# Two attention heads in the two row halves of TensorE, keys as differences, exponentials over two banks

## The diff under test

The two heads of a pair lie in the two row halves (64 partitions each) of one q and one k tensor. A step S takes a tile of head 0 and the tile of head 1 that lies LAG = 4 behind it, so a layer has 68 steps, of which 60 hold two tiles. A tile's scores are three matmuls over 64 rows, issued alternately for the two heads, and a fourth with the shift in the first two tiles of every eight. The keys of later tiles are stored as the difference from the keys two tiles back, and the scores of a bank go on accumulating. ScalarE takes each exponential of a step over two banks at once. Maxima go in groups of one matmul for each head, with one reduction over both banks. One product bank is left in place of two, and its evictions on ScalarE come behind both exponentials of a step. The copies of q and k by DMA go.

```diff
+LAG = 4
+QK_STEPS = {2: 2, 0: 4, 3: 6, 1: 8}
+V_STEPS = {(1, 0): 12, (1, 1): 14, (2, 0): 28, (2, 1): 30, (3, 0): 44, (3, 1): 50}
-        q_a = sb("q_a", [P, 2, 2, N], F16)
-        q_b = sb("q_b", [P, 2, 2, N], F16)
-        k_a = sb("k_a", [P, 2, 2, N], F16)
-        k_b = sb("k_b", [P, 2, 2, N], F16)
+        q_hi = sb("q_hi", [P, 2, N], F16)
+        q_lo = sb("q_lo", [P, 2, N], F16)
+        k_hi = sb("k_hi", [P, 2, N], F16)
+        k_lo = sb("k_lo", [P, 2, N], F16)
+        k_step = sb("k_step", [P, 2, N], F16)
+        k_f32 = sb("k_f32", [P, N], F32)
+        k_gap = sb("k_gap", [P, COLS], F32)
-        s_bank = [bank("s_bank0"), bank("s_bank1")]
-        o_bank = [bank("o_bank0"), bank("o_bank1")]
-        m_bank = [bank("m_bank0"), bank("m_bank1"), o_bank[1]]
-        g_bank = [bank("g_bank0"), bank("g_bank1")]
+        s_bank = [two_banks("s_bank0"), two_banks("s_bank1")]
+        m_bank = two_banks("m_bank")
+        o_bank, g_bank = bank("o_bank"), bank("g_bank")
...
+            def passes(L, S, h):
+                ...
+                first = mt < 2
+                high = (k_hi if first else k_step)[rows, st, keys]
+                three = [(high, qh, first), (high, ql, False), (k_lo[rows, st, keys], qh, False)]
+                return three + ([(k_shift[rows, :], q_shift[rows, :], False)] if first else [])
-                pe.matmul(s[:, :], k_a[:, st, h, keys], q_a[:, st, h, half_cols(nh)], start=True, stop=False)
-                pe.matmul(s[:, :], k_b[:, st, h, keys], q_b[:, st, h, half_cols(nh)], start=False, stop=True)\
-                    .then_inc(s_made, 1)
+                if S >= 2:
+                    pe.wait_ge(p_made, L * STEPS + S - 1)
+                of_head = {h: passes(L, S, h) for h in heads_at(S)}
+                for k in range(max(len(those) for those in of_head.values())):
+                    for h, those in of_head.items():
+                        ...
+                        last = pe.matmul(s_of[S % 2][h], those[k][0], those[k][1], start=those[k][2], stop=(k == len(those) - 1),
+                                         skip_group_check=True)
+                last.then_inc(s_made, 1)
...
+                for b, (h, u, i) in group:
+                    ...
+                    last = pe.matmul(m_of[b], q_hi[own(h), p % 2, nt * P:(nt + 1) * P], k_hi[own(h), p % 2, half_cols(mh)],
+                                     start=True, stop=True)
+                last.then_inc(max_made, 1)
...
-                act.activation(p_f32[:, j % RING, half_cols(T % 2)], s[:, :], ACT.Exp, scale=EXP_SCALE)
-                act.activation(p_hi[:, u % 2, T % MT, :], s[:, :], ACT.Exp, scale=EXP_SCALE).then_inc(p_made, 1)
+                if len(heads) == 2:
+                    source, whole = s_bank[S % 2][:, :, :], p_f32[:, r, :].rearrange("p (h n) -> p h n", h=2)
+                    ...
+                act.activation(whole, source, ACT.Exp, scale=EXP_SCALE)
+                act.activation(high, source, ACT.Exp, scale=EXP_SCALE).then_inc(p_made, 1)
+                for it in late:
+                    evict(of_layer(L, it))
...
+            def split_keys(L, p, nh):
+                ...
+                subtract(k_gap[:, 0:size], k_f32[:, late], k_f32[:, early_cols])
+                subtract(k_step[:, st, late], k_f32[:, late], k_f32[:, early_cols])
+                dve.wait_ge(k_split, base + (2 if nh else 3))
+                subtract(k_lo[:, st, late], k_gap[:, 0:size], k_step[:, st, late])
```

More of the change, by code:

```diff
@@ L116, in build_program @@
         for p in range(PAIRS):
+            if p:
+                items += [("turn", L, p - 1, 0)]
             if p < PAIRS - 1:
-                items += [("qk", L, p + 1, k) for k in range(4)]
+                items += [("qk", L, p + 1, b) for b in sorted(QK_STEPS, key=QK_STEPS.get)]
             else:
@@ L121, in build_program @@
             if p:
-                items += [("turn", L, p - 1, half) for half in range(NH)]
+                items += [("turn", L, p - 1, 1)]
             if p < PAIRS - 1:
@@ L126, in build_program, with keys_of @@
     INDEX = {item: n for n, item in enumerate(items)}
+    def keys_of(item):
+        return item[0] == "qk" and item[3] >= 2
+    LOWFREE = {item: n for n, item in enumerate(i for i in items if not keys_of(i))}
+    IN_G = [i for i in items if not (i[0] == "turn" and i[2:] == (PAIRS - 1, 0))]
     PROJ_INDEX = {it: n for n, it in enumerate(PROJ_ORDER)}
@@ L149, in build_program @@
[L149 to L202, removed]
-        if p < PAIRS - 1:
[L205 to L210, removed]
@@ L212, in build_program, with heads_at, place @@
-    SIDE = [side_slots(p) for p in range(PAIRS)]
+    def heads_at(S):
+        return [h for h in range(2) if 0 <= S - LAG * h < TILES]
+    def place(S, h):
+        return MT * h + (S - LAG * h) % MT
+    RESTS_OF = {}
+    for S in range(STEPS):
+        for h in heads_at(S):
+            RESTS_OF[S, h] = len(RESTS_OF) + 1
+    POOL_RESTS = len(RESTS_OF) - 2
+    OPEN_GROUPS = [((i % 2, (0, 0, i)),) for i in range(MT)]
+    EARLY_GROUPS = [((0, (1, 0, i)), (1, (1, 0, i + 1))) for i in (0, 2)]
@@ new lines, in build_program @@
+    step_groups = {S: [] for S in range(STEPS)}
+    for S in range(2):
+        step_groups[S].append(((0, (1, 0, 4 + 2 * S)), (1, (1, 0, 5 + 2 * S))))
+    for S in range(2, 6):
+        step_groups[S].append(((0, (0, 1, 2 * S - 4)), (1, (0, 1, 2 * S - 3))))
+    for S in range(4, 6):
+        step_groups[S].append(((0, (1, 1, 2 * S - 8)), (1, (1, 1, 2 * S - 7))))
+    for S in range(6, 8 * 7 + 2):
+        group = []
+        if S < 8 * 7 - 2:
+            group.append((0, (0, 2 + (S - 6) // MT, (S - 6) % MT)))
+        group.append((1, (1, 1, S - 2)) if S < 10 else (1, (1, 2 + (S - 10) // MT, (S - 10) % MT)))
+        step_groups[S].append(tuple(group))
@@ new lines, in build_program @@
+    groups = []
+    for L in range(LAYERS):
+        groups += [(L, g) for g in OPEN_GROUPS + EARLY_GROUPS + [g for S in range(STEPS) for g in step_groups[S]]]
+    READ_INDEX = {g: n for n, g in enumerate(groups)}
+    GROUPS = len(groups) // LAYERS
+    assert sorted(at for _, g in groups[:GROUPS] for _, at in g) == [(h, n, i) for h in range(2) for n in range(2 * PAIRS) for i in range(MT)]
+    GROUP_WAIT, held_by = [], {}
+    for n, (L, g) in enumerate(groups):
+        GROUP_WAIT.append(max((held_by[b] + 1 for b, _ in g if b in held_by), default=None))
+        held_by.update({b: n for b, _ in g})
@@ new lines, in build_program @@
+    SHIFT_AT = {2 + 4 * j: ((0, (j + 1) // 2) if j % 2 else (1, j // 2)) for j in range(UNITS - 1)}
+    SHIFTS = {(0, 0): 0, **{at: n + 1 for n, at in enumerate(SHIFT_AT.values())}}
+    DIVIDE_AT = {10 + 4 * u: u for u in range(UNITS - 2)}
+    DIVIDE_AT[66] = UNITS - 2
+    SUMS = {S: (2 * (S - 7), 2 * (S - 7) + 1) for S in range(7, 63)}
+    SUMS.update(LATE_SUMS)
+    assert [z for S in sorted(SUMS) for z in SUMS[S]] + list(CLOSE_SUMS) == list(range(UNITS * MT))
+    PRE, POST = {S: [] for S in range(STEPS)}, {S: [] for S in range(STEPS)}
@@ new lines, in build_program, with deal_item @@
+    EVICT = {S: [] for S in range(STEPS)}
+    EVICT_LATE = {S: [] for S in range(STEPS)}
+    def deal_item(it, size, S):
+        POST[S].append((it, 0, size // 2))
+        PRE[S + 1].append((it, size // 2, size))
+        EVICT_LATE[S + 1].append(it)
+    for p in range(PAIRS - 1):
+        for b, S in QK_STEPS.items():
+            deal_item(("qk", p + 1, b), 3 * CT, 2 * MT * p + S)
+    for (p, half), S in V_STEPS.items():
+        deal_item(("v", p, half), 4 * 3 * CT, S)
+    for (p, half), S in TURN_STEPS.items():
+        POST[S].append((("turn", p, half), 0, 1))
+        if p < PAIRS - 1:
+            EVICT[S + 1].append(("turn", p, half))
@@ L214, in of_layer @@
+    for it, (first, last) in zip(HELD, HELD_STEPS):
+        for S, (k0, k1) in spread(3 * (CT - 1), first, last).items():
+            POST[S].append((("held", *it), k0, k1))
     def of_layer(L, it):
@@ L554, in _ @@
             pool.engine_nop().then_inc(means_filled, 1)
-            clear_first_q(0)
             step(pool.memset(minus_half[:, :], -0.5))
+            step(pool.memset(k_shift[:, :], 0.0))
+            step(pool.memset(q_shift[:, :], 0.0))
+            for h in range(2):
+                step(pool.memset(k_shift[h * HALF:h * HALF + 1, :], SHIFT_UNIT))
             for st in range(2):
-                for h in range(2):
-                    r = shift_row(h)
-                    step(pool.memset(k_b[own(1 - h), st, h, :], 0.0))
-                    step(pool.memset(k_b[r:r + 1, st, h, :], SHIFT_UNIT))
-                    step(pool.memset(q_b[own(1 - h), st, h, :], 0.0))
                 step(pool.memset(v[:, st, :, :, HALF:HALF + 1], 1.0))
@@ L692, in project @@
                 for k in range(k0, k1):
-                    last = pe.matmul(o[:, :], *terms[k], start=(k == 0), stop=(k == len(terms) - 1))
```

(191 more changed lines are left out.)

536 lines of the change are left out of this document (186 added, 350 removed).

## What the kernel has to compute

```python
def _L0_conv_ref(x, w_qkv, w_proj, gamma, beta):
    qkv = jnp.einsum('oc,bcn->bon', w_qkv, xf).reshape(B, 3, nh, hd, N)
    q, k, v = (qkv[:, 0], qkv[:, 1], qkv[:, 2])
    attn = jnp.einsum('bhdn,bhdm->bhnm', q, k) * scale
    attn = jax.nn.softmax(attn, axis=-1)
    out = jnp.einsum('bhnm,bhdm->bhdn', attn, v)
    out = jnp.einsum('oc,bcn->bon', w_proj, out.reshape(B, C, N))
    ...                                    # group norm over 8 groups
    return normed + x

def _L1_conv_ref(x, norm_w, norm_b, qkv_w, qkv_b, proj_w, proj_b):
    h = group_norm(x, norm_w, norm_b)
    ...                                    # the same attention, with biases
    return x + conv1x1(h, proj_w, proj_b)
```

## Baseline

| what | value |
|---|---|
| median of 3 runs | 485.08 us (484.96 to 485.49) |
| the profiled execution's own time | 485.26 us |
| its span, slowest core | 483.7 us |
| granted clock of the cores | 0.999 to 1.0 |
| TensorE busy | 460.8 us (95%) |
| ScalarE busy | 383.9 us (79%) |
| GpSimd busy | 327.5 us (68%) |
| VectorE busy | 324.5 us (67%) |
| exponentials of layer 0 | begin at 30.8 us, the last half-row eviction behind them at 224.1 us |
| exponentials of layer 1 | 274.0 us to 464.5 us |

### One profiled run, no edit

How to read it: one execution, slowest core, us unless ns; L and a number is a source line. 1 busy time by engine, 2 the same in 40 slices (tenths; PEclk the granted TensorE clock), 3 DMA queues, 4 the chain that set the end, 5 groups by cost and what they waited for, 6 DMA issues and landing times.

```text
span 483.7 us, 15032 instructions; the slowest of 8 cores (482.1 to 483.7 us)
## 1 busy us (share of the span) xinstructions
PE 460.8 (95%) x5387; PEld 288.5 (60%) x5387; DVE 324.5 (67%) x606; ACT 383.9 (79%) x720; POOL 327.5 (68%) x296
## 2 busy tenths in 40 slices
PE   7899999999999999999988899999999999999997
PEld 4454666567655666556564446765676566665564
DVE  3888685787569857825689876957674688573034
ACT  4967788899988998996648677988988889979830
POOL 7665678578966897994013655884788658979910
DMA  7910150010000400200000101200100002000004
GB/s 193 302 31 11 31 137 2 23 23 3 3 7 19 132 2 4 67 3 3 1 1 14 27 7 26 66 2 19 28 3 2 3 22 68 2 4 2 1 24 152
DMA packets 10999, 17.78 MB, mean 37 GB/s; under 512 B 1456, under 2 KB 6064, under 8 KB 10928
## 3 DMA queue, kind: packets, MB, share of 16 engines
q1 hardware_dynamic: 10928, 16.83, 12.9%
HBM read 10.50 MB, written 2.10 MB: 26 GB/s over the span
## 4 chain that ended last, share of the span: by engine, by line
PE 76%; ACT 9%; issue 6%; DVE 4%; DMA 2%; SPq 1%; POOL 1%; ACTq 0%; DVEq 0%; POOLq 0%
PE g_bank L662 18%; PE s_bank L739 11%; PE s_bank L740 10%; PE m_bank L678 7%; PE o_bank L758 5%; PE o_bank L759 5%; PE o_bank L760 5%; PE g_bank L693 3%; ACT p_f L1047 3%; ACT p_hi L1048 3%; PE o_bank L678 3%; PE s_bank L693 2%; DMA x_f<-x 2%; PE m_bank L693 2%; PE g_bank L713 1%
## 5 line engine op out<-in xcount | busy, mean ns | idle before, releaser
L571 POOL TENSOR_TENSOR p_lo<-p_f,p_hi 128x512 f16<-128x512 f32 x252 | 294.0, 1185 | 85.9 <-ACT p_hi L1048 84.5
L1047 ACT ACTIVATE p_f<-s_bank 128x512 f32<-128x512 f32 x256 | 154.4, 603 | 44.9 <-PE s_bank L740 41.1
L1048 ACT ACTIVATE p_hi<-s_bank 128x512 f16<-128x512 f32 x256 | 154.6, 604 | 0.0
L1173 DVE TENSOR_REDUCE maxes<-m_bank 128x1 f32<-128x512 f32 x182 | 121.5, 685 | 29.5 <-PE m_bank L678 28.2
L739 PE MATMUL s_bank<-q_a,k_a 128*128 128x512 f16 x256 | 97.0, 379 | 7.7 <-ACT p_hi L1048 3.1
L759 PE MATMUL o_bank<-v,p_hi 128*128 128x64 f16 x960 | 99.4, 193 | 0.5 <-issue 0.5
L758 PE MATMUL o_bank<-v,p_hi 128*128 128x65 f16 x960 | 99.4, 194 | 0.4 <-DVE o_pair L1194 0.4
L760 PE MATMUL o_bank<-v,p_lo 128*128 128x65 f16 x960 | 99.0, 193 | 0.0
L740 PE MATMUL s_bank<-q_b,k_b 128*128 128x512 f16 x256 | 96.8, 378 | 0.0
L758 PEld LDWEIGHTS o_bank<-v,p_hi 128*128 128x128 f16 x960 | 88.5, 97 | 8.7 <-issue 1.4
L759 PEld LDWEIGHTS o_bank<-v,p_hi 128*128 128x128 f16 x960 | 88.0, 99 | 8.1 <-issue 0.7
(11 more groups left out here) (245 smaller groups left out, 748.6 us busy)
## 6 DMA issues: line engine op xcount, KB each, us to landing
w_in<-w_qkv SPq DMA_DIRECT2D x5, 768.0 KB, 8.1
x_f<-x SPq DMA_DIRECT2D x8, 256.0 KB, 8.1
proj_in<-w_proj SPq DMA_DIRECT2D x4, 512.0 KB, 6.2
k_b<-k_a SPq DMA_DIRECT2D x16, 128.0 KB, 2.3
q_a<-q_a SPq DMA_DIRECT2D x14, 128.0 KB, 2.3
out<-y SPq DMA_DIRECT2D x7, 256.0 KB, 2.8
y<-w_qkv SPq DMA_DIRECT2D x2, 768.0 KB, 12.7
w_in<-w_qkv SPq DMA_DIRECT2D x4, 192.0 KB, 5.6
```

The costliest lines, as they stand in the source:

```text
L571: pool.tensor_tensor(p_lo[:, u % 2, mt, :], p_f32[:, T // 2 % RING, half_cols(T % 2)], p_hi[:, u % 2, mt, :], ALU.subtract).then_inc(p_res ...
L1047: act.activation(p_f32[:, j % RING, half_cols(T % 2)], s[:, :], ACT.Exp, scale=EXP_SCALE)
L1048: act.activation(p_hi[:, u % 2, T % MT, :], s[:, :], ACT.Exp, scale=EXP_SCALE).then_inc(p_made, 1)
L1173: dve.tensor_reduce(maxes[:, h, mh, nt:nt + 1], m[:, :], AX.X, ALU.max).then_inc(max_read, 1)
```

## Timing with the edit

Change in run time: +8.8%.

The changed kernel takes 527.83 us (527.01 to 528.87) against 485.02 us, a ratio of 1.088 (95% interval 1.086 to 1.091). The forecast was 466 us.

A forecast was written before the change was run, and what follows sets the result against it. TensorE was taken to bound attention, with GpSimd holding steps without products; gains of 11 and 8 us in the layers and about 1 us in the openings gave 485.1 - 20 = 465 us, 466 with jitter, range 450 to 484.

The forecast's parts named there:

- the sum: Whole kernel: 11 and 8 us gained in the two layers' attention, about 1 us in the openings, 485.1 - 20 = 465 us.
- TensorE bounds the attention stage of each layer.: Attention, kernel before: TensorE is busy 187.45 of 193.30 us in the first layer, 185.65 of 190.50 us in the second.
- The halves share the array.: Attention scores and maxima: matmuls in the two row halves run together, an assumption given nine in ten.
- The rival named in the forecast: Attention scores: halves run in turn, 89 us a layer instead of 55, kernel about 553 us; chance of slower 0.18.
- TensorE therefore loses some 17 us of 190 a layer, the rest of its work being unchanged.: Attention, TensorE: scores fall from 55 to 51 us a layer, and fewer maxima issues save 13 us.
- the 34 us that the forecast gives to pairing: Attention of both layers: TensorE's time saved by paired scores and maxima, some 17 us a layer.
- the key splits cost time: about 1 us gained: Openings: dropped DMA copies and half-height evictions save time, key splits cost some, about 1 us gained in all.
- Steps at 3.0 us with products and 2.4 us without: Attention steps: TensorE sets 3.0 us with key, query or value products; GpSimd's two subtractions set 2.4 us without.
- Some jitter from the single product bank: Whole kernel: jitter from keeping one product bank lifts the forecast from 465 to 466 us.
- A clock that stays full: Attention: TensorE was at a full clock in the kernel before, and the new matmuls were priced at 0.215 us.

## Afterwards

### Why the prediction was wrong

Forecast were 466 us, a gain of 19; measured were 527.8 us, a loss of 43, outside the range of 450 to 484.

**The main cause of the outcome is two costs that the sum left out: TensorE's changes between 64-row and 128-row matmuls, and the key splits on VectorE (the subtractions that make the keys' differences and rests), in the path of TensorE's maxima.** With every 64-row matmul put back on 128 rows and one of every two that had run side by side left out, so that the changes go and the issue time stays, the kernel's span on one die fell from 524.6 to 503.9 us; with the key splits cut to 8 columns it fell to 502.2; with both to 478.9, below the 482 to 485 us of the kernel before. From one execution to the next these spans differ by up to 2 us.

- *TensorE bounds the attention stage of each layer.* Right for the kernel before (187.45 busy of 193.30 us). Behind the change it no longer did all the time: 190 busy of 211 us.
- *The halves share the array.* Right. Two 64-row matmuls for the two heads start 0.00 to 0.01 us apart, and the next pair follows after 0.22 us. By the rule of the Trainium skill, "TensorE: Matmul & The Clock Gate", Part 3, distinct row groups run concurrently, and the trace agrees. The rival named in the forecast, halves one after the other at 553 us, did not happen: the kernel got slower in a way that the forecast did not name.
- *"TensorE therefore loses some 17 us of 190 a layer, the rest of its work being unchanged."* This is the step that failed first. It put the changes of row mode at nothing. A step of the new loop (the scores of one tile of each head, with the maxima, products and sums beside them) goes from 128-row to 64-row matmuls and back at least once, and each change costs 0.095 us (0.31 in place of 0.215 us between starts). The trace counts 149 changes in each direction over both layers: 298 x 0.095 us = 28 us of the 34 us that the forecast gives to pairing. Taking them away gave 19 to 21 us. The kernel before with nothing changed but its maxima on 64 rows took 514.2 in place of 486.0 us, at full clock. The Trainium skill, "TensorEngine Tiling (Array Packing)", Key Properties, states that a change of tiling mode drains TensorE; the trace agrees, and 0.095 us is its price here.
- *In the openings "the key splits cost time: about 1 us gained".* This is the second step that failed: the splits were priced only in the openings. In the loop VectorE does them between two maxima reads, behind an eviction that itself stands behind both exponentials. TensorE's next maxima wait for that read: 34.4 us of waits, where the kernel before had 1.1 us. Cutting the splits to 8 columns took the waits to 18.0 us and the kernel from 527.8 to 508.8 us. The kernel has one two-bank buffer for maxima (read in 1.22 us) in place of three single ones (0.68 us); how much of the wait comes from that was not tested.
- *Steps at 3.0 us with products and 2.4 us without, so 43, 46, 46 and 47 us for the four pairs of heads.* In layer 0 the pairs took 60.5, 53.2, 50.7 and 46.9 us. The exponentials of the product steps in which nothing stalled start 3.3 us apart, and 3.1 without changes of row mode; most steps without products take 1.8 to 2.9. What wasn't in the sum are the stalled steps: in the first pair those of 5.7, 7.9 and 6.3 us (steps 2, 4 and 6 of layer 0).
- *"Some jitter from the single product bank": 1 us.* The term itself was near: TensorE waits 0.6 us for that bank in the changed kernel. But the engines are tied more tightly than it says. Moving VectorE's late evictions behind the next maxima reads cut TensorE's wait for maxima from 34.4 to 11.9 us, but brought 27.3 us of waits for the product bank, and the kernel took 533.1 us.
- *A clock that stays full.* The forecast took it as given. Behind most of the waits of 1.9 to 3.3 us in the attention the granted clock falls to the lower level, 1.2 GHz, and matmuls of 512 columns then start 0.43 us apart; behind three of them (those that end at 69.6, 175.4 and 387.0 us) it does not. A mean of 0.96 and 0.94 over 211 and 214 us means at most 8 and 13 us of full-clock time withheld, an estimate that counts the idle time too. Matmuls that nobody reads, put into the idle time of the first steps, raised the clock from 0.78 to 0.88 in the first 29 us of layer 0's attention, and the kernel took 524.8 us, 3 us less. What the clock alone costs was not separated.

What stays open: the forecast of 466 us is a span of some 464 us (1.5 us less, as with the kernel before), and the kernel with neither cost is at 478.9. These 15 us lie in the first pair of heads of each layer: its 16 steps take 55 and 50 us there, where the sum had 43 each, and one step of layer 0 still takes 7.5 us, at a clock of 0.92 around it; the later pairs are near their terms of the sum. How the excess divides between the single maxima buffer, the late evictions, the first key splits, which that kernel leaves whole in layer 0, and the clock was not separated.

### What to carry to other kernels

Packing two matmuls into the row halves pays per pair, but every change between packed and whole matmuls is a price of its own (0.095 us, nearly half of a 512-column matmul): count the changes, and put as many packed matmuls as possible between two of them. Before giving a third or second bank away for wider instructions, follow who waits for the engine that reads it: 39 us of key splits on VectorE, busy for 334 of 526 us and so no bound, cost 19 us because they stood in front of a read that the bound engine waited for. And when TensorE starts to wait where it had none, look at the granted clock as well: here its mean went from 1.00 to 0.96 and 0.94 in the two attention stretches.

### What the runs showed of the hardware

The change between 128-row and 64-row matmuls cost 0.095 us in either direction, and the same behind matmuls of 65 columns (0.125 in place of 0.03 us between starts). It doesn't depend on pairing: lone 64-row maxima in the kernel before paid it too (0.31 and 0.32 us between starts).

A VectorE subtraction of two float32 operands in SBUF waited for GpSimd's: k_gap over 512 columns took 1.64 us (116.31 to 117.95), while k_step over the same columns, right behind it, took 0.68; cut to 8 columns k_gap still took 1.12 us in the same place, and 0.15 at best elsewhere. GpSimd was in the middle of two subtractions then:

```profile
115.13 2.27 POOL L527 TENSOR_TENSOR p_lo<-p_f,p_hi 128x512 f16<-128x512 f32 x2 [0.96 <-ACT p_hi L1010]
118.43 2.72 POOL L527 TENSOR_TENSOR p_lo<-p_f,p_hi 128x512 f16<-128x512 f32 x2 [1.03 <-ACT p_hi L1010]
```

k_gap ends 0.55 us behind the end of the first of these groups (117.40), about the time of its own work. In layers 0 and 1 together VectorE's 42 splits took 38.7 us; at 0.42 us for 256 columns and 0.68 us for 512, the times of undisturbed ones, it would be 22 us, an estimate, so much of what the splits cost can be this waiting. The Trainium skill, "SBUF — State Buffer", Summary: rules for kernel authors, says that a VectorE instruction with two SBUF inputs and a GpSimd one that reads SBUF block each other until the first is done, and the trace agrees.

ScalarE gained little from two banks an instruction: the two exponentials of a tile of 512 columns start 0.49 us apart in the kernel before, and those of 1024 columns 0.92 us (113.05 to 113.97) in the changed one, so the wider form saves 0.06 us of 0.98.
